# Moving root, normalization and side-network work between blocks of a four-layer conditioned stack on Trainium2

## The chip, the cores and the metric

The kernel runs on one core of one Trainium2 chip. The metric is device time in microseconds (us) for one execution; smaller is better. V below is the start of a stage's variance step on VectorE (line 367), which recurs once per chunk.

## The reference

The input x is 64 sequences of 64 tokens with 256 features (4096 tokens), with a condition vector of 256 per sequence. Four layers follow one another:

- L0: layer norm, modulation by shift and scale from the condition, attention with 16 heads of 64, gated residual; then layer norm, modulation, `gelu(h @ W1 + b1) @ W2 + b2` with 1024 hidden features, gated residual.
- L1: the same form with RMS norm, rotary attention of 16 heads of 16, and a SwiGLU network of 682 (padded to 768) hidden features.
- L2: layer norm, rotary attention, Gelu network of 1024, then a gate network `x + (gelu(v) * tanh(g)) @ W_out + b`, v and g being 512 features each from `x @ W_fc`.
- L3: a small network makes weights from the condition: `h = gelu(layernorm(cond) @ W1 + b1)`, `w = h @ W2 + b2` (16,384 columns), cut into four low-rank factors of rank 8 per sequence; then `y = gelu((x @ a1) @ b1) @ a2 @ b2 + x`.

## The kernel before, in words

x lies in SBUF for the whole run, features on partitions (2 halves, k), tokens along the free axis, and is worked through in 8 chunks of 512 tokens. The stages run one after the other with a barrier between them: attention 0, Gelu stage b0, attention 1, SwiGLU stage b1, attention 2, Gelu stage b2, gate stage c2, low-rank stage. In every stage each engine has an instruction list written out by hand; semaphores tie them together, and no engine reorders.

`feed_forward` holds b0, b1, b2 and c2. A chunk has n_m blocks of 128 hidden features: 8 in the Gelu stages, 6 in b1, 4 in c2. Matrix products are split in three (`split3`, lines 441 to 443: high part times low part, low times high, high times high), so a block's up product is 12 matmuls over two inputs in c2 and 6 otherwise, and its down product 6.

In a Gelu stage, for block m of chunk c:

- TensorE: the up product of block m+3 (at m = 0 those of 3 and 4, at m = 1 none; from m = 5 on they are blocks 0, 1 and 2 of chunk c+1, called up8, up9 and up10 here). At m = 7 then the variance matmuls (`pe_var`, lines 336 and 337) of chunk c+2. Then the down product of block m, which waits for `split_g` of block m. After it, at one m, the mean matmuls (`pe_mean`, line 344) of chunk c+2. up8 waits for HL of chunk c+1.
- ScalarE: two Gelus of block m (lines 1153 and 1154), which wait for `split_g` of block m-2; at m = 0 `act_rstd` (lines 287 to 292): a table load, Ln and Exp of the variance of chunk c+1, after which the next Gelu loads its table again; at m = 4 `act_hh` (line 296), the high part HH of H of chunk c+1; at m = 4 and 5 the square (line 278) and the high part of the sum (line 283) of chunk c+2.
- VectorE: `split_g` (line 1203, Gl = Gf - Gh); at m = 1 `dve_norm` (lines 372, 374, 376: three Newton operations; line 380 or 384: the scaling of both halves); at m = 3 `dve_d` (line 362, x minus mean of chunk c+2); at m = 4 `dve_hl` (line 388, HL = H - HH); after m = 7 `dve_v` (line 367), `split_g` of block 0 of chunk c+1, and the two residual operations (line 452).
- GpSimd: `pool_h` (lines 323 and 330: two multiplications and two additions that make H of chunk c+1), in chunk 6 two to six weight splittings of the next stage (line 206), `pool_ss` (line 312), `pool_sql` (line 316), then `residual_pool` (lines 461 and 463: x += RT).

So the chain for one chunk is: V, `act_rstd`, Newton, scaling, H, HH, HL, up8, and 30 matmuls later the variance matmuls of the next V. A chunk's work for chunk c+1 is called late, that for c+2 early. When no chunk is left, the late and early work is that of the next stage (b0: attention 1, which has no mean; b2: only the split of x).

In the gate stage (n_m = 4) TensorE does the up product of one block ahead (at m = 0 blocks 1 and 2, at m = 1 block 3, at m = 2 none, at m = 3 block 0 of the next chunk), then the down product, then `hyper.tensor`. ScalarE does Gelu and tanh (lines 1156 and 1158), then `hyper.scalar`. VectorE does `split_g` (lines 1192, 1201, 1203), then `hyper.vector`. `Hyper` is L3's small network, cut into slots s = 0, 1, 2, ...: slot 0 transposes the normalized condition, slot 1 is its first product, slots 2 to 9 are eight products with W2 (line 1873) and, in slots 3 to 6, four transposes (line 1882). `slot(c, m)` gives s = 2c at m = 1 and 2c+1 at m = 3, for TensorE, ScalarE and VectorE alike. ScalarE copies a product out (line 1904), VectorE adds the bias (lines 1935 and 1944). The layer norm of the condition (VectorE lines 1919 to 1929 with ScalarE's Sqrt, line 1891) is in slot 0.

```
s = 2 * c + {1: 0, 3: 1}.get(m, -99)
return s if s >= 0 else None
```

Of the kernel before, what the change touches and what calls it, by code (L numbers as in the profile page):

```python
# [51 lines left out]
def cond_stack_kernel(nc, io):  # L52
    ctx = ExitStack()
    with ctx:
# [179 lines left out]
        class Front:  # L234
# [132 lines left out]
                nc.vector.tensor_scalar(V1[:], self.var_bank, self.eps, None, ALU.add).then_inc(f_v.h, 1)  # L367

            def dve_norm(self, dve, c):

                dve.wait_ge(f_rs.h, self.at(f_rs, c + 1))
                nc.vector.scalar_tensor_tensor(out=V3[:], in0=V2[:], scalar=-0.5, in1=V2[:], op0=ALU.mult, op1=ALU.mult).then_inc(f_n1.h, 1)
                dve.wait_ge(f_n1.h, self.at(f_n1, c + 1))
                nc.vector.tensor_tensor(V3[:], V3[:], V1[:], ALU.mult).then_inc(f_n2.h, 1)
                dve.wait_ge(f_n2.h, self.at(f_n2, c + 1))
                nc.vector.scalar_tensor_tensor(out=V3[:], in0=V3[:], scalar=1.5, in1=V2[:], op0=ALU.add, op1=ALU.mult).then_inc(f_n3.h, 1)
                dve.wait_ge(f_n3.h, self.at(f_n3, c + 1))
                r = V3[:].unsqueeze(1).to_broadcast([P, DH, CH])
                if self.centred:
                    nc.vector.tensor_tensor(Dv[:], Dv[:], r, ALU.mult).then_inc(f_n.h, 1)  # L380
                else:
                    dve.wait_ge(f_h.h, self.at(f_h, c))
                    self.x_ready(dve, c)
                    nc.vector.tensor_tensor(Dv[:], X[:, :, tok(c)], r, ALU.mult).then_inc(f_n.h, 1)
# [651 lines left out]
        def feed_forward(st, nxt, l, bcol_in, bcol_out, off_work, hyper=None):  # L1036

            if True:
# [37 lines left out]
                def at_m(f):  # L1076

                    if not f.centred:
                        return None, None, None, 3, 4
                    return (None, 2, 3, 4, 5) if n_m == 8 else (None, 1, 2, 3, 4)  # L1080

                M_NORM, M_HH, M_HL = (1, 4, 4) if n_m == 8 else (1, 3, 3)

                with nc.Block() as block:
                    @block.sync
# [55 lines left out]
                    @block.scalar  # L1141
                    def _(act):
                        def body(c, p, more):
                            for m in range(n_m):
                                g = c * n_m + m
                                act.wait_ge(a_ps.h, a_ps.at(g + 1))
                                act.wait_ge(g_lo.h, g_lo.at(g - 1))
                                src = up_bank(0, m)[:]
                                if kind == "swiglu":
                                    nc.scalar.activation(Gf[m % 2][:], src, ACT.Silu).then_inc(g_act.h, 1)  # L1150
                                elif kind == "gelu":
                                    act.wait_ge(g_used.h, g_used.at(g - 3))
                                    nc.scalar.activation(Gf[m % 2][:], src, ACT.Gelu, bias=bias(0, m))  # L1153
                                    nc.scalar.activation(Gh[m % 4][:], src, ACT.Gelu, bias=bias(0, m)).then_inc(g_act.h, 1)  # L1154
                                else:
                                    nc.scalar.activation(Gf[m % 2][:], src, ACT.Gelu, bias=bias(0, m)).then_inc(g_act.h, 1)
                                if gate:
                                    nc.scalar.activation(Gt[m % 2][:], BK[2 + m % 2][:], ACT.Tanh, bias=bias(1, m)).then_inc(g_act.h, 1)
                                f, cc, pp = late(fr, nf, c, p, more)
                                if hyper:  # L1160
                                    hyper.scalar(act, c, m)
                                if gate:
                                    if f and m == 0:
                                        f.x_act(act, cc, pp)
                                    continue
                                if f and f.norm and m == 0:
                                    f.act_rstd(act, cc)
                                if f and f.norm and m == M_HH:
                                    f.act_hh(act, cc, pp)
                                elif f and m == M_HH:  # L1170
                                    f.x_act(act, cc, pp)
                                f, cc = early(fr, nf, c, more)
                                if f:
                                    m_xh, _, _, m_sq, m_sqh = at_m(f)
                                    if m == m_xh and not f.whole(cc):
                                        f.act_xh(act, cc)
                                    if m == m_sq:
                                        f.act_square(act, cc)
                                    if m == m_sqh:
                                        f.act_sqh(act, cc)  # L1180
                                if more == 1 and wt:
                                    wt.high(act, 1)
                        chunks(act, body, gate)

                    @block.vector
                    def _(dve):
# [20 lines left out]
                        def body(c, p, more):  # L1207
                            for m in range(n_m):
                                g = c * n_m + m
                                if m > 0:  # L1210
                                    split_g(g, m)
                                f, cc, pp = late(fr, nf, c, p, more)
                                if hyper:
                                    hyper.vector(dve, c, m)
                                if gate:
                                    if f and m == 0:
                                        f.x_dve(dve, cc, pp)
                                    continue
                                if f and f.norm and m == M_NORM:
                                    f.dve_norm(dve, cc)  # L1220
                                if f and f.norm and m == M_HL:
                                    f.dve_hl(dve, cc, pp)
                                elif f and m == M_HL:
                                    f.x_dve(dve, cc, pp)
                                f, cc = early(fr, nf, c, more)
                                if f and m == at_m(f)[2]:
                                    f.dve_d(dve, cc)
                            if not gate:
                                f, cc = early(fr, nf, c, more)
                                if f:  # L1230
                                    f.dve_v(dve, cc)
                            if more:
                                split_g((c + 1) * n_m, 0)
                            dve.wait_ge(g_used.h, g_used.at((c + 1) * n_m))
                            if gate:
                                for mo in range(DH):
                                    nc.vector.scalar_tensor_tensor(out=X[:, mo, tok(c)], in0=O2[:, mo, :], scalar=bias_cols[:, bcol_out + mo:bcol_out + mo + 1],
                                                                   in1=X[:, mo, tok(c)], op0=ALU.add, op1=ALU.add).then_inc(out_taken.h, 1)
                            else:
                                residual_dve(dve, c, l, G_M, bcol_out, O2)  # L1240
# [552 lines left out]
        class Hyper:  # L1793
# [45 lines left out]

            def slot(self, c, m):  # L1840

                s = 2 * c + {1: 0, 3: 1}.get(m, -99)
                return s if s >= 0 else None

            def tensor(self, pe, c, m):
# [37 lines left out]
                    last.then_inc(l3_tr.h, 1)  # L1883

            def scalar(self, act, c, m):
                s = self.slot(c, m)
                if s is None:
                    return
                if s == 0:
                    act.wait_ge(l3_ln.h, l3_ln.at(6))  # L1890
                    nc.scalar.activation(self.st[:, 3:4], self.st[:, 2:3], ACT.Sqrt).then_inc(l3_act.h, 1)
                    act.wait_ge(l3_pe.h, l3_pe.at(1))
                    nc.scalar.activation(self.aT[:].rearrange("p k b -> p (k b)"), S2[:, 0, 0:DH * B], ACT.Copy).then_inc(l3_act.h, 1)
                elif s == 1:
# [9 lines left out]
                    nc.scalar.activation(self.AsT[n % 2][:], S2[:, 0, :], ACT.Copy).then_inc(l3_cp.h, 1)  # L1904

            def vector(self, dve, c, m):
                s = self.slot(c, m)
                if s is None:
                    return
                st, ada, ada2, gB = self.st, self.ada, self.ada2, self.gB  # L1910
                if s == 0:
                    dve.wait_ge(l3_in.h, l3_in.at(112))
                    done = [0]

# [12 lines left out]
                    step(nc.vector.scalar_tensor_tensor(out=ada[:], in0=ada2[:], scalar=st[:, 4:5], in1=gB[:, 0], op0=ALU.mult, op1=ALU.mult))  # L1927
                    step(nc.vector.tensor_tensor(ada2[:], ada[:], gB[:, 1], ALU.add))
                    step(nc.vector.tensor_copy(st[:, 5:6], st[:, 4:5]))
                if s >= 3 and s - 3 < 4:  # L1930
                    n = s - 3
                    dve.wait_ge(l3_tr.h, l3_tr.at(n + 1))
# [234 lines left out]
```

## Time and profile before

| | |
|---|---|
| median of 3 runs (lowest, highest) | 2146.8 us (2143.79, 2148.41) |
| the profiled execution, its span | 2146.22 us, 2144.4 us |
| TensorE matmuls busy | 1917.3 us (89%) |
| VectorE, ScalarE, GpSimd busy | 1335.8, 995.1, 819.1 us |
| mean granted TensorE clock | 0.958 |
| Gelu stages | about 636 to 856 and 1714 to 1924 us |
| gate stage | about 1925 to 2109 us |

The span is the profiled execution from its first instruction to its last. Engines are named PE (TensorE matmul), PEld (TensorE weight load), DVE (VectorE), ACT (ScalarE) and POOL (GpSimd). A granted clock of 1.00 is 2.4 GHz, one of 0.50 is 1.2 GHz. Ends of matmuls are modelled: consecutive ones overlap in the record, and what counts is the distance between their starts.

### The profile page before, as it was taken

Reading aid. Unit: us, or ns where it says so; the run is one execution under the profiler, and the core shown is the slowest. Engines: PE = TensorE matmul, PEld = TensorE weight load, DVE = VectorE, ACT = ScalarE, POOL = GpSimd, SP = SyncE. Lnnn points to the kernel's source line nnn. Section 1 sums busy time; section 2 is a strip of 40 time slices with the busy share of each in tenths; the row PEclk is TensorE's granted clock in tenths of the full one; section 3 lists DMA queues with packets and bytes.
Section 4 is the critical chain, followed back from the end, with each engine's and each line's share of the span. In section 5 each row is a group of like instructions: output and inputs, shape, how many; then the busy total and the mean of one; then the engine's idle time right before and its main releaser. Section 6 shows DMA issues by size and latency. Waiting matters only on the chain. (4 is left out here: it accounts for less than half of the span.)

```text
span 2144.4 us, 44671 instructions
## 1 busy us (share of the span) xinstructions
PE 1917.3 (89%) x17318; PEld 1484.1 (69%) x17318; DVE 1335.8 (62%) x2028; ACT 995.1 (46%) x1693; POOL 819.1 (38%) x731
## 2 busy tenths in 40 slices
PE   6999999999979997788878899978999799988898
PEld 4777777877867775566666677756777677766675
DVE  4454555455545554698888577767988655554455
ACT  3433443444346665455555333324555466643222
POOL 1220211021113444677778233456778633340000
PEclk8999999999989999799998999989999999998999
DMA  5100000000020000100000000010000000003222
GB/s 192 59 2 2 2 2 2 2 2 2 2 65 1 0 0 3 43 2 3 2 1 1 27 0 0 0 40 2 2 0 2 6 25 0 0 12 101 82 70 79
DMA packets 26172, 44.97 MB, mean 21 GB/s; under 512 B 3984, under 2 KB 11984, under 8 KB 25872
## 3 DMA queue, kind: packets, MB, share of 16 engines
q1 hardware_dynamic: 24720, 42.26, 5.9%
q8 instruction: 132, 2.16, 0.4%
q10 hardware_dynamic: 1280, 0.23, 0.1%
q14 instruction: 40, 0.33, 0.1%
HBM read 36.18 MB, written 6.29 MB: 20 GB/s over the span
## 5 line engine op out<-in xcount | busy, mean ns | idle before, releaser
L1203 DVE TENSOR_TENSOR Glb<-Gfb,Ghb 128x512 fp32r<-128x512 f32 x176 | 165.2, 948 | 97.6 <-ACT Ghb L1154 95.9
L441 PE MATMUL bank<-HH,W1b 128*128 128x512 f32 x448 | 184.8, 412 | 16.1 <-PEq L1483 7.2
L323 POOL TENSOR_TENSOR Tm<-Dv,MOD 128x512 f32<-128x512 f32 x94 | 108.5, 1174 | 228.1 <-DVE Dv L380 157.2
L443 PE MATMUL bank<-HH,W1b 128*128 128x512 f32 x448 | 177.1, 395 | 0.0
L442 PE MATMUL bank<-HL,W1b 128*128 128x512 f32 x448 | 176.8, 395 | 0.0
L441 PE MATMUL O<-Ghb,W2b 128*128 128x512 f32 x352 | 143.0, 406 | 36.7 <-DVE Glb L1203 36.7
L461 POOL TENSOR_TENSOR spare<-RT 128x1 f32<-128x1 f32 x32 | 6.5, 202 | 404.3 <-DVE RT L452 404.3
L312 POOL TENSOR_TENSOR XS<-Tm 128x512 f32<-128x512 f32 x48 | 69.5, 1448 | 218.8 <-ACT Tm L278 213.9
L1360 PE MATMUL bank<-WQKa,HH 128*128 128x512 f32 x256 | 97.2, 465 | 47.5 <-DVE HL L388 26.0
L443 PE MATMUL O<-Ghb,W2b 128*128 128x512 f32 x352 | 138.0, 392 | 0.0
L442 PE MATMUL O<-Glb,W2b 128*128 128x512 f32 x352 | 137.7, 391 | 0.0
L620 PE MATMUL bank<-WV,H 128*64 128x128 f32 x2048 | 118.9, 274 | 1.9 <-ACT Q L629 1.9
L620 PEld LDWEIGHTS bank<-WV,H 128*64 128x64 f32 x2048 | 111.2, 137 | 13.3 <-issue 13.2
L1634 ACT ACTIVATE PTa<-bank 128x512 f32<-128x512 f32 x128 | 69.5, 593 | 102.5 <-PE bank L1514 100.2
L441 PEld LDWEIGHTS bank<-HH,W1b 128*128 128x128 f32 x448 | 85.8, 192 | 41.4 <-issue 17.8
L647 DVE COPY VP<-bank 128x512 f32<-128x512 f32 x32 | 22.1, 692 | 146.2 <-PE bank L620 146.2
L441 PEld LDWEIGHTS O<-Ghb,W2b 128*128 128x128 f32 x352 | 66.2, 188 | 67.5 <-DVE Glb L1203 54.9
L441 PE MATMUL bank<-HH,WQK 128*128 128x512 f32 x256 | 106.9, 418 | 3.8 <-DVE HL L388 3.8
L1153 ACT ACTIVATE Gfb<-bank,bias_cols 128x512 f32<-128x512 f32 x128 | 87.9, 686 | 45.8 <-PE bank L443 37.3
L836 ACT ACTIVATE PT<-bank 128x512 f32<-128x512 f32 x64 | 38.3, 598 | 147.7 <-PE bank L741 147.6
L330 POOL TENSOR_TENSOR H<-Tm,MOD 128x512 f32<-128x512 f32 x94 | 98.6, 1069 | 11.8 <-POOL Tm L323 10.6
L443 PE MATMUL bank<-HH,WQK 128*128 128x512 f32 x256 | 101.0, 395 | 0.0
(259 smaller groups left out, 5211.7 us busy)
## 6 DMA issues: line engine op xcount, KB each, us to landing
w<-l_w_dram SPq DMA_DIRECT2D x33, 256.0 KB, 3.4
X<-xT_dram SPq DMA_DIRECT2D x16, 256.0 KB, 6.7
out_dram<-XO SPq DMA_DIRECT2D x8, 512.0 KB, 2.8
wm<-w_mods_dram SPq DMA_DIRECT2D x4, 768.0 KB, 5.3
W2b_f<-l_w_dram SPq DMA_DIRECT2D x11, 256.0 KB, 5.1
WQK_f<-l_wqk_dram SPq DMA_DIRECT2D x8, 256.0 KB, 8.9
W1b_0f<-l_w_dram SPq DMA_DIRECT2D x8, 256.0 KB, 3.7
wm<-w_mods_dram SPq DMA_DIRECT2D x4, 384.0 KB, 6.5
```

The source lines that it names most:

```text
L312: nc.gpsimd.tensor_tensor(XS[:], Tm[:, 0], Tm[:, 1], ALU.add).then_inc(f_ss.h, 1)
L323: nc.gpsimd.tensor_tensor(Tm[:, k].rearrange("p (b t) -> p b t", t=T), Dv[:, k].rearrange("p (b t) -> p b t", t=T), m, ALU.mult).then_inc( ...
L330: last = nc.gpsimd.tensor_tensor(H32[p][:, k].rearrange("p (b t) -> p b t", t=T), Tm[:, k].rearrange("p (b t) -> p b t", t=T), m, ALU.add)
L441: nc.tensor.matmul(out, w_lo_ap, x_hi, start=first, stop=False)
L442: nc.tensor.matmul(out, w_hi_ap, x_lo, start=False, stop=False)
L443: return nc.tensor.matmul(out, w_hi_ap, x_hi, start=False, stop=last)
L620: last = nc.tensor.matmul(BK[hf][h2 * T:(h2 + 1) * T, b * P:(b + 1) * P], H32[p][:, k, bb * T:(bb + 1) * T], WV[:, k, h2, jj:jj + 2, :], s ...
L836: nc.scalar.activation(PT[(j + 1) % 2][:].rearrange("p t q -> p (t q)"), TRA[:], ACT.Copy).then_inc(pt_sb.h, 1)
L1153: nc.scalar.activation(Gf[m % 2][:], src, ACT.Gelu, bias=bias(0, m))
L1203: nc.vector.tensor_tensor(Gl[m % gb][:], gf, Gh[m % gb][:].bitcast(F32), ALU.subtract).then_inc(g_lo.h, 1)
L1360: last = nc.tensor.matmul(QKB[:], (HH, HL)[xp][p][:, k, t * P:(t + 1) * P], WQK[wp][:, k], start=(i == 0 and k == 0), stop=(i == 2 and k = ...
L1634: nc.scalar.activation(PT[:, 4 * i:4 * i + 4].rearrange("p r q -> p (r q)"), bank[:], ACT.Copy).then_inc(pt_sb.h, 1)
```

## The change

In stages with 8 blocks: `act_rstd` goes from m = 0 to m = 2, the Newton operations and the scaling (now two functions) from m = 1 to m = 2, `pe_mean` from 2 to 3, `dve_d` from 3 to 4, `dve_hl` from 4 to 5, the square from 4 to 5 and the sum's high part from 5 to 6; where the early work has no mean, the square goes from 3 to 5 and the high part from 4 to 6. `act_hh` stays at m = 4. b1 keeps its places. In the gate stage TensorE issues slot 2c at m = 2 of chunk c (was 1) and slot 2c+1 at m = 0 of chunk c+1 (was 3 of chunk c); ScalarE and VectorE take slot 2c at m = 3 and slot 2c+1 at m = 2 of chunk c+1. The condition's layer norm and its Sqrt stay at chunk 0, m = 1. Waits, tiles and instructions are the same.

```
-                        return None, None, None, 3, 4
-                    return (None, 2, 3, 4, 5) if n_m == 8 else (None, 1, 2, 3, 4)
-
-                M_NORM, M_HH, M_HL = (1, 4, 4) if n_m == 8 else (1, 3, 3)
+                        return (None, None, None, 5, 6) if n_m == 8 else (None, None, None, 3, 4)
+                    return (None, 3, 4, 5, 6) if n_m == 8 else (None, 1, 2, 3, 4)
+
+                M_RSTD, M_NEWTON, M_NORM, M_HH, M_HL = (2, 2, 2, 4, 5) if n_m == 8 else (0, 1, 1, 3, 3)
...
-                                if f and f.norm and m == 0:
+                                if f and f.norm and m == M_RSTD:
                                     f.act_rstd(act, cc)
...
+                                if f and f.norm and m == M_NEWTON:
+                                    f.dve_newton(dve, cc)
                                 if f and f.norm and m == M_NORM:
-                                    f.dve_norm(dve, cc)
+                                    f.dve_scale(dve, cc)
...
             def slot(self, c, m):
 
-                s = 2 * c + {1: 0, 3: 1}.get(m, -99)
+                s = 2 * c + {2: 0, 0: -1}.get(m, -99)
+                return s if s >= 0 else None
+
+            def after(self, c, m):
+
+                s = 2 * c + {3: 0, 2: -1}.get(m, -99)
                 return s if s >= 0 else None
...
             def scalar(self, act, c, m):
-                s = self.slot(c, m)
+                if (c, m) == (0, 1):
+                    act.wait_ge(l3_ln.h, l3_ln.at(6))
+                    nc.scalar.activation(self.st[:, 3:4], self.st[:, 2:3], ACT.Sqrt).then_inc(l3_act.h, 1)
+                s = self.after(c, m)
                 if s is None:
                     return
                 if s == 0:
-                    act.wait_ge(l3_ln.h, l3_ln.at(6))
-                    nc.scalar.activation(self.st[:, 3:4], self.st[:, 2:3], ACT.Sqrt).then_inc(l3_act.h, 1)
...
             def vector(self, dve, c, m):
-                s = self.slot(c, m)
-                if s is None:
-                    return
                 st, ada, ada2, gB = self.st, self.ada, self.ada2, self.gB
-                if s == 0:
+                if (c, m) == (0, 1):
...
+                s = self.after(c, m)
+                if s is None:
+                    return
```

## Rows read from the trace of the kernel before

**Rows 1.** The page's first part: busy time, share, instructions.

```profile
PE 1917.3 (89%) x17318; PEld 1484.1 (69%) x17318; DVE 1335.8 (62%) x2028; ACT 995.1 (46%) x1693; POOL 819.1 (38%) x731
```

**Rows 2.** Windows, b0, chunks 1, 6 and 7: bounds, length, busy times, clock, DMA, GB/s.

```profile
667.08:693.38 26.30, 24.64 (x103) 18.99 (x102) 15.02 (x18) 17.57 (x24) 10.34 (x8) 1.00 0.00 0
...
798.58:826.44 27.86, 23.79 (x99) 18.00 (x98) 14.06 (x17) 16.87 (x25) 13.13 (x10) 1.00 0.00 1
826.44:853.31 26.87, 20.75 (x86) 15.45 (x84) 15.86 (x19) 13.50 (x20) 13.47 (x20) 1.00 0.00 1
```

**Rows 3.** Timeline of PE, b0 chunk 1: start, length, instruction, idle before and releaser.

```profile
671.89 0.39 PE L442 MATMUL O<-Glb,W2b 128*128 128x512 f32 x1
672.12 0.39 PE L443 MATMUL O<-Ghb,W2b 128*128 128x512 f32 x1
...
673.29 0.50 PE L441 MATMUL O<-Ghb,W2b 128*128 128x512 f32 x1 [0.78 <-DVE Glb L1203]
...
677.21 0.50 PE L441 MATMUL O<-Ghb,W2b 128*128 128x512 f32 x1 [0.88 <-DVE Glb L1203]
```

**Rows 4.** Timeline of DVE, the same chunk.

```profile
667.08 0.69 DVE L367 TENSOR_SCALAR V<-S 128x512 f32<-128x512 f32 x1 [3.44 <-PE S L337]
...
668.67 1.41 DVE L452 SCALAR_TENSOR_TENSOR RT<-O,bias_cols,MOD 128x512 f32<-128x512 f32 x2 [0.30 <-PE O L443]
671.72 1.52 DVE L1203 TENSOR_TENSOR Glb<-Gfb,Ghb 128x512 fp32r<-128x512 f32 x1 [1.64 <-ACT Ghb L1154]
673.16 0.68 DVE L372 SCALAR_TENSOR_TENSOR V<-V 128x512 f32<-128x512 f32 x1
...
675.33 1.23 DVE L380 TENSOR_TENSOR Dv<-Dv,V 128x1024 f32<-128x1024 f32 x1
676.47 2.14 DVE L1203 TENSOR_TENSOR Glb<-Gfb,Ghb 128x512 fp32r<-128x512 f32 x2
...
683.85 1.22 DVE L388 TENSOR_TENSOR HL<-H,HH 128x1024 fp32r<-128x1024 f32 x1
```

**Rows 5.** Timeline of POOL, the same chunk.

```profile
670.30 2.39 POOL L463 TENSOR_TENSOR X<-X,RT 128x1024 f32 x1
676.76 2.75 POOL L323 TENSOR_TENSOR Tm<-Dv,MOD 128x512 f32<-128x512 f32 x2 [4.07 <-DVE Dv L380]
679.83 2.04 POOL L330 TENSOR_TENSOR H<-Tm,MOD 128x512 f32<-128x512 f32 x2 [0.33 <-POOL Tm L323]
```

**Rows 6.** Timeline of ACT, the same chunk.

```profile
669.12 1.28 ACT L1153 ACT_TABLE_LOAD   x1
...
681.91 1.06 ACT L296 ACTIVATE HH<-H 128x1024 fp32r<-128x1024 f32 x1 [3.40 <-POOL H L330]
```

**Rows 7.** Timeline, b2 chunk 6: V, POOL's weight splittings, the first load of up8.

```profile
1876.94 0.69 DVE L367 TENSOR_SCALAR V<-S 128x512 f32<-128x512 f32 x1 [3.46 <-PE S L337]
...
1891.79 3.54 POOL L206 TENSOR_TENSOR W1c<-W1c_0f,W1c 128x512 fp32r<-128x512 f32 x2
...
1894.23 0.19 PEld L441 LDWEIGHTS bank<-HH,W1b 128*128 128x128 f32 x1 [0.48 <-DVE HL L388]
```

**Rows 8.** Waits in the gate stage (total, times, longest); PE's timeline, chunk 4.

```profile
PE O L441 <- DVE Glc L1203: 18.5, 6, 4.9
...
2049.93 0.50 PE L441 MATMUL O<-Ghc,W2c 128*128 128x512 f32 x1 [2.58 <-DVE Glc L1203]
```

**Rows 9.** Windows: after a gap in b0 chunk 6, after two in the gate stage.

```profile
816.30:820.00 3.70, 3.12 (x12) 2.01 (x12) 2.87 (x2) 2.68 (x6) 2.50 (x2) 1.00 0.00 0
...
1947.00:1951.50 4.50, 4.48 (x11) 3.52 (x12) 1.68 (x3) 0.00 (x0) 0.00 (x0) 0.50 0.26 92
...
2050.50:2053.90 3.40, 3.40 (x10) 2.61 (x9) 1.12 (x2) 0.00 (x0) 0.00 (x0) 0.50 0.03 6
```

**Rows 10.** Timeline of ACT, gate stage, chunks 0 and 1.

```profile
1938.87 0.20 ACT L1891 ACTIVATE st<-st 64x1 f32<-64x1 f32 x1 [2.60 <-DVE st L1924]
...
1968.60 0.60 ACT L1904 ACTIVATE AsT<-S 128x512 f32<-128x512 f32 x1 [8.77 <-PE S L1873]
```

More of the change, by code:

```diff
@@ L369, in dve_norm, with dve_newton @@
             def dve_norm(self, dve, c):
+                self.dve_newton(dve, c)
+                self.dve_scale(dve, c)
+            def dve_newton(self, dve, c):
                 dve.wait_ge(f_rs.h, self.at(f_rs, c + 1))
@@ L376, in dve_norm, with dve_scale @@
                 nc.vector.scalar_tensor_tensor(out=V3[:], in0=V3[:], scalar=1.5, in1=V2[:], op0=ALU.add, op1=ALU.mult).then_inc(f_n3.h, 1)
+            def dve_scale(self, dve, c):
                 dve.wait_ge(f_n3.h, self.at(f_n3, c + 1))
```

## The prediction

> **What bounds the kernel now.** The page's busy shares come first: TensorE has 89% against 62% for VectorE [rows 1], so time is lost where TensorE waits in a dense stage, or where a chain returns on itself once a chunk. Windows from V to V in b0 give the chunk's period: 26.30 us at full clock in chunks 1 to 5 of both Gelu stages, 27.86 in chunk 6 of b0 and 26.87 in its chunk 7 to the end of the residual [rows 2]. In TensorE's timeline product matmuls start 0.23 apart though each is recorded as 0.39 long [rows 3]; a start at 0.78 and one at 0.88 after the recorded end of the one before are thus 0.94 and 1.04 late, with 0.11 more each, as the first after a pause is 0.11 slower. That is 2.2 us a chunk. Both wait for `split_g`: of block 1, since ScalarE ran the root at m = 0 and its Gelu came late, and of block 2, since VectorE had the norm ahead of it [rows 4]. TensorE is the bound otherwise, so a chunk without pauses would take 24.1.
>
> In the gate stage the waits say that the down product waits 18.5 us in six waits for `split_g` [rows 8]; five are of 2.58 to 4.93, one in each of chunks 0 to 4. The ScalarE copy that takes out a product stands there with 8.77 idle ahead of it, waiting for the product, and block 2's Gelu is queued behind it [rows 10]. After each of the five pauses the clock is at 0.50 for 3.4 to 4.5 us, with 10 or 11 matmuls in it [rows 9].
>
> **The gate stage.** Nothing is added. Pauses: after the change block 2's Gelu is issued ahead of the take, and its VectorE work too; the product is asked for a block later. TensorE has up3, down1 and down2 between slot 2c+1's product and its take, and an up product of the next chunk behind slot 2c's. So I take the pauses of chunks 1 to 4 as gone: 18.5 less 0.6 for the sixth and less 4.93 for chunk 0 leaves 13.0. In chunk 0 Sqrt and its table change stay ahead of block 2's Gelu: Sqrt ends at 1939.07 [rows 10], a table load of 1.28 [rows 6] and five operations of about 0.6 each end at 1943.4, against 1942.1 when TensorE is through; the pause shrinks from 4.93 to about 1.5, which saves 3.4. Clock: ten matmuls at half rate cost 0.2 more each; the overlapping records make it eight to ten a pause, 1.6 to 2.0, in all 8.4. Sum: 13.0 + 3.4 + 8.4 = 24.8; I take 24.5. It is covered by VectorE and ScalarE, which are idle half the time here; a slot's bias addition at m = 2 behind block 2's `split_g` could delay block 3's by 1.2, which TensorE's 4 us of work hide. The SyncE queue issues the loads and the write-outs in the same order; the last product moves from chunk 4 to chunk 5, with two chunks of cover behind it. Bounds: 0 pauses closed in chunk 0 and the clock staying low there gives 19; 27 if its pause closes.
>
> **The Gelu stages, one chunk in steady state.** I follow the chain from V = 0. dve_v and `split_g` of block 0 end at 1.3. Block 2's Gelus can start only then, since they reuse its buffer; two of them end at 2.6. Table load 1.28, Ln and Exp 1.3: the root is there at 5.3, against 3.1 before. VectorE: the residual ends at 3.0 (before 668.67 + 1.41 - 667.08) [rows 4], splits of blocks 1 and 2 follow at once. GpSimd's x += RT takes 2.39 [rows 5] and before ran from 3.2 to 5.6; the split that met it was recorded with 1.52 instead of 0.69 and ended 0.55 after it [rows 4]. Now two splits stand in front of it, so it slides to about 4.2 to 6.6, and the first Newton operation, which has both inputs in SBUF, ends at 6.6 + 0.55 = 7.1. Before it ended at 6.76. So the norm is not later by the two blocks of its move but by 0.35: TensorE's blocks pass faster, VectorE's chain stays.
>
> The Trainium skill (SBUF — State Buffer, section "Who interferes with whom") states that a VectorE operation with two SBUF inputs and a GpSimd one that reads SBUF take the shared ports for a whole instruction, whoever issues first. By this rule, the trace agrees (0.55 after the end, not a slower rate), the addition delays Newton; without it Newton would end at 6.0 and the chunk be about 1.1 shorter than in my sum.
>
> From there: scaling ends at 9.8 (before 676.56, 9.48), H at 15.15 (before 679.83 + 2.04 = 681.87, 14.8) [rows 4, 5]. HH starts on ScalarE at once [rows 6]. Now comes what the move of `dve_hl` costs. Before, HL stood behind `split_g` of block 4 and ended at 683.85 + 1.22 = 685.07, 3.2 after H [rows 4]. Now it stands behind that of block 5, whose Gelus are behind HH: HH to the next Gelu 0.97, second Gelu 0.57 later and 0.68 long, split 0.61, HL 1.22: 4.1 after H, V + 19.3. up8 waits for HL. Before, up8 started at V + 18.8 (26.30 less 7.5: 32 starts of 0.228 and the tail of 0.4) with TensorE the late one; with its two pauses gone TensorE asks for it at 16.6. It stands 2.7 us. From HL to the next V it is 0.05 + 0.11 + 30 x 0.228 + 0.23 + 0.44 = 7.7, so the period is 26.95: 0.65 longer than before. The two pauses turn into one larger one at up8. Five chunks in two stages: +6.5. Chunk 0 has no x += RT: Newton comes 0.7 earlier, HL only 0.3 later than TensorE's old pace allows, so -0.3 a stage, -0.6.
>
> **The ends of the stages.** b0 chunk 6 has no mean and its square no longer stands at m = 3 in front of block 4's Gelus: HL ends at 19.1 instead of 19.8 and the pauses behind it go: -1.3. Chunk 7: block 4 runs freely, blocks 5 and 6 wait for ScalarE's HH and for GpSimd's sums: -1.0. b2 chunk 6: GpSimd splits six pieces of the gate's weights right behind H, two in 3.54 with a VectorE operation between them [rows 7]. Before, HL met the end of one and up8 started at 1894.23, V + 17.3. Now block 5's split and HL each meet one and lose about 1.2: HL at 21.6, +4.2 (bounds +2.5 and +5), and a pause of 6.6 at which the clock surely falls, +1.5. Sum: -2.3 + 5.7 = +3.4.
>
> **The clock at up8.** A pause of 2.1 to 2.4 in b0 chunk 6 left it at 1.00 [rows 9]; one of 2.58 in the gate stage was followed by 0.50 [rows 8, 9], but there 1.9 us of products with few columns in use (line 1873) went ahead of the pause. Mine is 2.7 with dense work on both sides. A fall costs 8 matmuls x 0.2 = 1.6, all of it on the chain. Bounds over ten chunks: 0 and +16. By duration it is nearer to the row that fell, by surroundings to the one that held; I take three of ten, +5.
>
> **Sum.** -24.5 + 6.5 - 0.6 + 3.4 + 5 = -10.2 on a profiled execution of 2146.22 us (span 2144.4 and 1.8 around it), which is 0.6 under the median. Predicted: 2146.8 - 10.2, about 2136.5. 0.2% is 4.3 us, about what a measurement of this kernel can tell from no change.
>
> **The rivals.**
> - *The clock holds* in all ten chunks: 5 less, 2131.5. Same chain; part of my range.
> - *The clock falls at every up8*: +11 on my sum, 2147.5. For it: 2.58 fell. Against: 2.1 to 2.4 among dense work held.
> - *The slower side: the clock falls at every up8 and stays low as long as after the first pause of the gate stage* (4.5 us at 0.50 [rows 9], 2.2 a chunk) or longer, up to the 7 us until the next variance matmuls (3.3 a chunk): 2131.5 + 22 to 33, so 2153 to 2164. It makes the kernel slower from 1.95 a chunk. Against: that fall had an idle stretch of 4.93 before it.
> - *Newton isn't held up by x += RT*, if the two don't exclude each other there: its first operation ends at 6.0, the period is 25.85, so 11 us less: 2125.5. Against: the split of 1.52.
> - *The pauses really close*, HL in time at 16.6: 24.1 a chunk, 12 x 2.2 = 26 less than before, 2096. It needs HL 2.7 earlier than the sum of its steps; nothing speaks for that.
> - *The gate stage gains little*, for a new wait (a slot's transposes behind the copy of the slot before, or VectorE's addition in front of block 3): a gain of 12 instead of 24.5, 2149. Against: a copy has a down product's 1.37 of cover.
>
> **How the numbers follow.** My forecast with zero to five falls (2131 to 2140) 0.55; clock falls at most chunks 0.15; Newton earlier 0.13; pauses close 0.03; gate gains little 0.08; slower by the long falls 0.06. Below 2142.5 lie nearly all of the forecast and of the cases that gain more, and a third of the falling clock: faster 0.75. Slower (over 2151.1) are the long falls, half of the gate case and a tenth of the falls: 0.11. Same: 0.14. The range takes in the early Newton without falls (2121) and most of the falling clock: 2120 to 2146; the likeliest case's own is 2129 to 2142.
>
> **What the profile after would show.** Right: V to V 26.8 to 27.1 in chunks 2 to 5; one pause of 2.5 to 2.9 per chunk at line 441 of `bank<-HH,W1b`, released by HL, and none released by Glb; Ln at V + 3.9; the first Newton operation recorded longer than 0.68; HL 4.1 after H. In the gate stage waits for Glc below 3 us in all and clock 1.00 from chunk 1 on. Wrong: period under 26, or over 28 (the clock); HL at the old distance from H; waits for As or AsT behind which a Gelu stands. My prediction is wrong if the GpSimd addition doesn't slide as I say, or if the gate stage has a wait I don't see.

## The result, and the profile after

The changed kernel takes 2137.89 us (median of 6 runs, 2133.79 to 2141.33) against 2146.37 us (2142.52 to 2148.87, 6 runs) before: ratio 0.996, 95% interval 0.9944 to 0.9975. The prediction was 2136.5, faster: 10.2 us less on a base of 2146.8, against a measured 8.5 between the two medians. The profiled span went from 2144.4 to 2133.0, 11.4 less.

The page's first line, beside [rows 1]: the same instructions, with VectorE and GpSimd recorded as busy for longer. The first Newton operation goes from 34.5 to 47.9 us over the whole run (VectorE's splits lose 7.8), GpSimd's x += RT from 76.8 to 83.0. I read the longer records as time in which the two hold each other up; experiments 5 and 8 test that for the Newton operations.

```profile
PE 1912.0 (90%) x17318; PEld 1488.2 (70%) x17318; DVE 1342.3 (63%) x2028; ACT 995.0 (47%) x1693; POOL 832.6 (39%) x731
```

Windows of b0: chunks 1, 2 and 6, and chunk 7 to the end of its residual, columns as in [rows 2].

```profile
664.79:691.61 26.82, 24.34 (x103) 19.07 (x102) 15.48 (x18) 17.34 (x24) 11.46 (x8) 1.00 0.00 0
691.61:719.88 28.27, 25.76 (x103) 20.14 (x102) 15.47 (x17) 16.16 (x23) 11.43 (x8) 0.94 0.00 0
...
801.79:831.11 29.32, 25.27 (x99) 20.29 (x98) 14.30 (x17) 16.16 (x23) 14.04 (x10) 0.88 0.00 1
831.11:856.69 25.58, 20.29 (x86) 15.45 (x84) 16.15 (x19) 13.63 (x19) 14.53 (x20) 1.00 0.00 1
```

Six of the ten steady chunks take 26.8; four take 28.3, and those have a stretch at a lower clock. TensorE's timeline around up8 of b0 chunk 2, where [rows 3] had two small pauses earlier in the chunk:

```profile
707.94 0.39 PE L449 MATMUL O<-Ghb,W2b 128*128 128x512 f32 x1
710.84 0.80 PE L447 MATMUL bank<-HH,W1b 128*128 128x512 f32 x1 [2.51 <-DVE HL L394]
...
713.14 0.63 PE L449 MATMUL bank<-HH,W1b 128*128 128x512 f32 x1
713.57 0.58 PE L447 MATMUL O<-Ghb,W2b 128*128 128x512 f32 x1
713.98 0.40 PE L448 MATMUL O<-Glb,W2b 128*128 128x512 f32 x1
```

There is one pause a chunk, released by HL. It is 2.90 from start to start, so 2.67 late, since starts are 0.23 apart otherwise; the record shows it as 2.51 of idle time. After it starts are 0.43 apart until 713.98. In chunk 1 the pause was as long (2.48 recorded) and they stay 0.23 apart. VectorE's timeline of b0 chunk 1, for [rows 4]:

```profile
664.79 0.69 DVE L367 TENSOR_SCALAR V<-S 128x512 f32<-128x512 f32 x1 [3.94 <-PE S L337]
...
670.07 1.73 DVE L376 SCALAR_TENSOR_TENSOR V<-V 128x512 f32<-128x512 f32 x1 [1.09 <-ACT V L292]
...
673.28 1.23 DVE L386 TENSOR_TENSOR Dv<-Dv,V 128x1024 f32<-128x1024 f32 x1
...
682.12 0.69 DVE L1209 TENSOR_TENSOR Glb<-Gfb,Ghb 128x512 fp32r<-128x512 f32 x1 [0.83 <-ACT Ghb L1160]
682.73 1.22 DVE L394 TENSOR_TENSOR HL<-H,HH 128x1024 fp32r<-128x1024 f32 x1
```

And GpSimd's, for [rows 5]:

```profile
668.39 2.86 POOL L469 TENSOR_TENSOR X<-X,RT 128x1024 f32 x1
674.71 2.75 POOL L323 TENSOR_TENSOR Tm<-Dv,MOD 128x512 f32<-128x512 f32 x2 [3.46 <-DVE Dv L386]
677.79 2.05 POOL L330 TENSOR_TENSOR H<-Tm,MOD 128x512 f32<-128x512 f32 x2 [0.33 <-POOL Tm L323]
```

The first Newton operation, 0.68 long before, is recorded with 1.73 and ends 0.55 after x += RT does (671.80, 671.25). HL ends at 683.95, V + 19.2, behind block 5's split. In b2 chunk 6, for [rows 7], HL takes 2.28 among GpSimd's weight splittings and ends at V + 21.2:

```profile
1902.77 2.28 DVE L394 TENSOR_TENSOR HL<-H,HH 128x1024 fp32r<-128x1024 f32 x1
```

The gate stage, for [rows 8]: TensorE's wait for Glc in total, ScalarE's wait for a product (total, times, longest), and TensorE's one large pause, in chunk 0.

```profile
PE O L447 <- DVE Glc L1209: 2.6, 2, 2.0
ACT AsT L1918 <- PE S L1886: 10.6, 4, 3.3
...
1955.83 0.50 PE L447 MATMUL O<-Ghc,W2c 128*128 128x512 f32 x1 [2.03 <-DVE Glc L1209]
```

ScalarE's wait was 37.5 us in four times before. The prediction named such a wait with a Gelu behind it as a sign of being wrong: it is there four times, but TensorE does not wait behind it: its two waits for Glc are the one of 2.03 in chunk 0, ahead of any product, and one of 0.55 in the last chunk.

The two spans as a ledger (V to V, the last chunks to the residual):

| part | before | after | difference | predicted |
|---|---|---|---|---|
| chunks 1 to 5 of b0 and b2 | 263.00 | 274.13 | +11.1 | +6.5 and +5 for the clock |
| chunk 0 of both | 81.33 | 80.77 | -0.6 | -0.6 |
| b0 chunk 6 | 27.86 | 29.32 | +1.5 | -1.3 |
| b0 chunk 7 | 26.87 | 25.58 | -1.3 | -1.0 |
| b2 chunk 6 | 26.14 | 31.45 | +5.3 | +5.7 |
| from b2's last residual to the end | 223.64 | 200.06 | -23.6 | -24.5 |
| stages with no edit | | | -3.9 | 0 |
| sum | | | -11.4 | -10.2 |

Nothing is edited in the last but one row. The ten kernels below are alike up to b0 and have its first V between 627.3 and 633.2, so I read that row as scatter from one execution to the next.

### The profile page after: what moved, and what is told of

Read it like the earlier page. It is cut to its first block and busy times, and to the rows that moved or that the text cites. A ratio compares the mean times of both kernels' runs of the same rounds, so it can differ in the third digit from the quotient of the medians.

```text
span 2133.0 us, 44671 instructions
## 1 busy us (share of the span) xinstructions
PE 1912.0 (90%) x17318; PEld 1488.2 (70%) x17318; DVE 1342.3 (63%) x2028; ACT 995.0 (47%) x1693; POOL 832.6 (39%) x731
## 5 line engine op out<-in xcount | busy, mean ns | idle before, releaser
L447 PE MATMUL bank<-HH,W1b 128*128 128x512 f32 x448 | 189.4, 423 | 53.7 <-DVE HL L394 38.3
L1209 DVE TENSOR_TENSOR Glb<-Gfb,Ghb 128x512 fp32r<-128x512 f32 x176 | 157.4, 908 | 76.5 <-ACT Ghb L1160 74.8
L449 PE MATMUL bank<-HH,W1b 128*128 128x512 f32 x448 | 180.0, 402 | 0.0
L467 POOL TENSOR_TENSOR spare<-RT 128x1 f32<-128x1 f32 x32 | 11.4, 356 | 406.2 <-DVE RT L458 406.2
L296 ACT ACTIVATE HH<-H 128x1024 fp32r<-128x1024 f32 x48 | 50.7, 1055 | 136.0 <-POOL H L330 129.2
L447 PE MATMUL bank<-HH,WQK 128*128 128x512 f32 x256 | 106.8, 417 | 4.0 <-DVE HL L394 4.0
L448 PEld LDWEIGHTS bank<-HL,W1b 128*128 128x128 f32 x448 | 87.9, 196 | 20.7 <-issue 3.4
```

The source lines that it names most:

```text
L296: nc.scalar.activation(HH[p][:], H32[p][:], ACT.Copy).then_inc(f_hh.h, 1)
L447: nc.tensor.matmul(out, w_lo_ap, x_hi, start=first, stop=False)
L448: nc.tensor.matmul(out, w_hi_ap, x_lo, start=False, stop=False)
L449: return nc.tensor.matmul(out, w_hi_ap, x_hi, start=False, stop=last)
L1209: nc.vector.tensor_tensor(Gl[m % gb][:], gf, Gh[m % gb][:].bitcast(F32), ALU.subtract).then_inc(g_lo.h, 1)
```

## The experiments

The kernel before had medians of 2145.6, 2145.6 and 2147.2 us beside the three groups of kernels.

**1 and 2. Each half of the change alone.** First the gate stage's edit with the Gelu places of before (shown), then the reverse.

```
-M_RSTD, M_NEWTON, M_NORM, M_HH, M_HL = (2, 2, 2, 4, 5) if n_m == 8 else ...
+M_RSTD, M_NEWTON, M_NORM, M_HH, M_HL = (0, 1, 1, 4, 4) if n_m == 8 else ...   # and at_m as before
```

> The kernel before with the gate stage's part of the change alone. My theory (the gate gain is its own and the Gelu part costs): 23 to 25 us less than the kernel before, about 2122, with the Gelu stages' periods at 26.30 as before. Rival (the two parts help each other, or the Gelu stages gave a share of the 8.5 us): 5 to 15 us less.

> The kernel before with the Gelu stages' part alone. My theory: 14 to 17 us more than the kernel before, about 2161, period 26.8 in chunks without a fall of the clock. Rival (the move of root and norm pays): equal to before or faster.

Gate only: 2121.71 us (2118.76 to 2124.59, 4 runs), 0.9886 (0.9862 to 0.991). Gelu only: 2159.49 us (2157.7 to 2166.0, 5 runs), 1.0068 (1.0044 to 1.0091). The halves are of opposite sign: about -24 and +14. A Gelu chunk of the first kernel has the period of before:

```profile
666.92:693.22 26.30, 24.66 (x103) 18.99 (x102) 15.03 (x17) 17.56 (x24) 10.33 (x8) 1.00 0.00 1
```

**3. HL back to block 4**, all else as changed.

```
-M_RSTD, M_NEWTON, M_NORM, M_HH, M_HL = (2, 2, 2, 4, 5) if n_m == 8 else ...
+M_RSTD, M_NEWTON, M_NORM, M_HH, M_HL = (2, 2, 2, 4, 4) if n_m == 8 else ...
```

> The changed kernel with dve_hl back at m = 4, all else as changed. My theory (up8 waits for HL only because it stands behind split_g of block 5): HL ends 2.3 after H, at V + 17.4, the pause at up8 shrinks from 2.7 to under 1 us, the period is 25.1, the clock stays up; 24 to 30 us less than the changed kernel, about 2110. Rival (the chain is held up earlier, at the root or at x += RT, and up8 waits all the same): within 5 us of the changed kernel.

2107.94 us (2103.75 to 2110.51, 4 runs), 0.9816 (0.9789 to 0.9842). Its period and VectorE's HL in that chunk:

```profile
666.15:691.59 25.44, 24.62 (x103) 19.00 (x102) 14.71 (x18) 16.33 (x23) 10.76 (x8) 1.00 0.00 1
```

```profile
682.33 1.22 DVE L394 TENSOR_TENSOR HL<-H,HH 128x1024 fp32r<-128x1024 f32 x1 [4.40 <-ACT HH L296]
```

HL ends at V + 17.4 instead of 19.2. This one place costs 30 us; with it back, the other later places of the Gelu stages (root, norm and the work for chunk c+2) are 14 us better than those of before (2107.94 against kernel 1's 2121.71). The period is 0.3 over what I expected: x - mean, behind HL, now makes the down product of block 5 wait for its split (0.51 by the idle time of TensorE's weight loads).

**4. Root and Newton in block 1** on top of it: (1, 1, 2, 4, 4).

> As e3_hl_at_4, with root and Newton operations at m = 1 and the scaling at m = 2. My theory (the rest of the chain is the root's wait for block 2's Gelus): scaling ends near V + 8.3 instead of 9.8, HL at V + 16, up8 no longer waits, period 24.1 to 24.5, 6 to 10 us less than e3_hl_at_4. Rival (split_g of block 2 now stands behind Newton and the pause comes back there): no gain over e3_hl_at_4, a pause at O<-Ghb released by Glb.

2102.51 us (2102.28 to 2102.81, 4 runs), 0.9793 (0.977 to 0.9815): 5.4 us below the last, not 6 to 10, with a period of 25.2 or 25.5, not 24.1 to 24.5. VectorE and GpSimd in b0 chunk 3:

```profile
723.22 0.68 DVE L376 SCALAR_TENSOR_TENSOR V<-V 128x512 f32<-128x512 f32 x1
723.94 2.78 DVE L378 TENSOR_TENSOR V<-V,V 128x512 f32<-128x512 f32 x1
726.75 0.69 DVE L380 SCALAR_TENSOR_TENSOR V<-V,V 128x512 f32<-128x512 f32 x1
```

```profile
723.31 2.85 POOL L469 TENSOR_TENSOR X<-X,RT 128x1024 f32 x1
```

The root comes earlier, but x += RT catches the second Newton operation instead of the first, and again releases it 0.55 after its own end. My expectation had forgotten it. The rival's pause is there too, at block 2's down product behind Glb (0.25 or 0.52 recorded), though not its "no gain".

**5. x += RT made small**, all else as changed. In the Gelu stages this kernel adds 4 of a chunk's 512 columns and leaves out the rest of the residual addition; it is there for its timing alone.

```
-nc.gpsimd.tensor_tensor(X[:, :, tok(c)], X[:, :, tok(c)], RT[:], ALU.add).then_inc(x_added.h, 1)
+nc.gpsimd.tensor_tensor(X[:, :, bass.ds(c * CH, 4)], X[:, :, bass.ds(c * CH, 4)], RT[:, :, 0:4], ALU.add).then_inc(x_added.h, 1)
```

> The changed kernel, in which the Gelu stages' x += RT adds 4 of the 512 columns only, so most of the residual addition there is left out. Theory of the prediction: the first Newton operation (1.73 us after the change, against 0.69 alone) is held by x += RT, which runs next to it; without it the norm, H, HH and HL come 1.0 to 1.1 us earlier, the pause ahead of up8 shrinks from 2.9 to about 1.8 us, and the period of the steady chunks goes from 26.82 to 25.7 to 25.9 us; with ten of them and fewer falls of the granted clock the kernel takes 2120 to 2128 us. Rival: x += RT holds nothing that sets the end (the wait for ScalarE's root sets Newton's start and the length of its first operation is its own), the period stays at 26.8 and the time at 2135 to 2140 us.

2115.28 us (2109.35 to 2121.25, 4 runs), 0.9855 (0.9819 to 0.9892). VectorE's and GpSimd's timelines, and the window:

```profile
672.26 0.69 DVE L376 SCALAR_TENSOR_TENSOR V<-V 128x512 f32<-128x512 f32 x1 [1.08 <-ACT V L292]
```

```profile
670.59 0.66 POOL L470 TENSOR_TENSOR X<-X,RT 128x8 f32 x1
```

```profile
666.98:692.78 25.80, 24.35 (x103) 19.08 (x102) 14.45 (x17) 17.34 (x24) 9.24 (x8) 1.00 0.00 1
```

The operation has its 0.69 again, ends at V + 6.0 and the period is 1.02 shorter, as the theory has it. The Trainium skill (SBUF — State Buffer, section "Who interferes with whom") calls the contention of the two engines an exclusive lock on a shared pair of ports; this pair of runs agrees: the operation ended after the addition instead of running beside it, and of the 1.04 that it lost the period gives back 1.02. The time is 5 us under the expectation: the pause ahead of up8 is 1.6 (1.45 to 1.47 recorded), the clock falls in no steady chunk, and the expectation had kept some of those falls.

**6. The pause filled** with eight products that nobody reads, all else as changed; the chain to HL stays.

```
+f, cc = early(fr, nf, c, more) if not gate else (None, None)
+if f and n_m == 8 and m == 5:
+    f.free_var(f, pe, cc)
+    for i in range(8):
+        nc.tensor.matmul(VBK, W1[0][0][:, 0, 0:P], HH[p][:, 0], start=True, stop=True)
```

> The changed kernel with eight more 128x512 products of TensorE ahead of up8 in the Gelu stages' chunks, about 1.8 us of work written to a bank nobody reads, so that the pause there shrinks without the chain that ends in HL changing. Theory: TensorE waits for HL, so added work in the pause costs nothing: the period of the steady chunks stays at 26.82 us, and because the pause is then about 1 us, the granted clock falls in none of them; the four chunks at 28.26 go to 26.82 (5.8 us less), chunk 6 of the first stage loses part of its fall (0 to 2 us less), and the kernel takes 2129 to 2133 us. Rival A: TensorE's amount of work sets the period, each of the 12 chunks grows by up to 1.8 us, and the time is 2150 to 2160 us. Rival B: the clock falls for another reason than the pause, the long chunks stay, and the time is 2136 to 2140 us.

2131.72 us (2128.47 to 2134.47, 5 runs), 0.9939 (0.9918 to 0.996). TensorE's timeline at up8, and the windows of b0 chunks 1 and 6:

```profile
685.15 1.98 PE L1130 MATMUL S<-HH,W1b 128*128 128x512 f32 x8
687.80 0.50 PE L447 MATMUL bank<-HH,W1b 128*128 128x512 f32 x1 [0.68 <-DVE HL L394]
```

```profile
668.58:695.42 26.84, 26.16 (x111) 20.58 (x110) 15.49 (x17) 17.32 (x24) 11.44 (x8) 1.00 0.00 1
...
802.84:829.52 26.68, 24.41 (x107) 19.82 (x106) 14.40 (x16) 16.05 (x23) 14.12 (x10) 1.00 0.00 0
```

More work, and 6 us less time. TensorE was not what set the period: 1.8 us of products a chunk cost 0.02. And it is the pause that lets the clock fall, since with it filled all ten steady chunks take 26.8 to 26.9. In b0 chunk 6 a pause of 2.27 (recorded) is left, the clock holds and the chunk is 2.64 shorter than in the changed kernel.

**7. x - mean behind split 5**, on top of kernel 4: at_m from (None, 3, 4, 5, 6) to (None, 3, 5, 5, 6).

> The kernel with the root and Newton in block 1, the scale in block 2 and HH and HL in block 4 (2102.5 us), and x - mean moved from behind split 4 to behind split 5 in the Gelu stages. Theory: x - mean, 1.2 us long, stands between HL and split 5, and the down products of block 5 wait 0.5 us for split 5 in each chunk; moved, that pause goes and nothing takes its place, because the squares and the variance have over 3 us of slack: the period goes from 25.3 to about 24.8 us, and the kernel takes 2096 to 2099 us. Rival: the period is TensorE's own work and the chain to HL, the pause ahead of up8 takes over what the other gives, and the time stays within 2 us of 2102.5; or x - mean now holds split 6 or the squares and the variance, and the time is 2103 to 2110 us.

2107.33 us (2101.81 to 2109.89, 4 runs), 0.9813 (0.9783 to 0.9843), the period 25.51 or 25.78. By TensorE's weight loads the 0.51 at block 5 goes, and block 6 waits for 0.81:

```profile
742.61 0.19 PEld L447 LDWEIGHTS O<-Ghb,W2b 128*128 128x128 f32 x1 [0.81 <-DVE Glb L1209]
```

The square waits for x - mean on ScalarE, and block 6's Gelus are queued behind the square. The squares had slack; what stands behind them had none. The rival's second half holds. The two medians' intervals overlap; it is the period, 0.3 longer in every steady chunk, that shows the loss.

**8. x += RT at the chunk's end**, on top of kernel 4. At the end of each chunk, after the sums of squares, GpSimd now issues the addition of the chunk before; the last chunk's own follows it.

```
 f.pool_sql(pool, cc)
 ...
+if n_m == 8:
+    if not isinstance(c, int) or c > 0:
+        residual_pool(pool, c - 1)
+    if not more:
+        nxt.fills(pool)
+        residual_pool(pool, c)
+    return
 ...
 residual_pool(pool, c)
```

> The kernel with the root and Newton in block 1, the scale in block 2 and HH and HL in block 4 (2102.5 us), and GpSimd's x += RT moved in the Gelu stages from the start of a chunk to its end, behind the sums of squares. Theory: x += RT holds Newton's second operation (2.78 us against 0.69 alone); moved, Newton ends 2.1 us earlier, the pauses of 0.67 us at the down product of block 2 and of 0.36 us at up8 close, V is held up by 0 to 0.4 us at the chunk's end, and the period falls from 25.2 to 25.5 to 24.3 to 24.7 us: 2091 to 2096 us. Rival: x += RT holds as much at its new place (the splits of blocks 6 and 7 and V), the period stays at 25.2 to 25.6 and the time at 2100 to 2105 us.

2086.55 us (2079.07 to 2089.14, 4 runs), 0.9705 (0.9678 to 0.9731): better than both kernels, and 4 us under the expectation. VectorE's timeline and the window of b0 chunk 3:

```profile
714.79 0.69 DVE L376 SCALAR_TENSOR_TENSOR V<-V 128x512 f32<-128x512 f32 x1
715.51 0.69 DVE L378 TENSOR_TENSOR V<-V,V 128x512 f32<-128x512 f32 x1
716.23 0.69 DVE L380 SCALAR_TENSOR_TENSOR V<-V,V 128x512 f32<-128x512 f32 x1
```

```profile
711.27:735.31 24.04, 24.04 (x103) 19.16 (x102) 13.49 (x18) 16.02 (x24) 10.33 (x8) 1.00 0.00 0
```

TensorE is busy for the whole 24.04, the 24.1 that the prediction gave for a chunk without pauses. Only with nothing left on the chain in front of it is TensorE the bound. V was not held up, and none of the waits for Glb or HL is left.

**9 and 10. The gate edit's two parts.** In kernel 9 the products are issued a block later, as changed, but taken out in the block of their issue; in kernel 10 they are issued where they were before, but taken out a block later.

```
 # 9, in after():            s = 2 * c + {2: 0, 0: -1}.get(m, -99)
 # 10, in slot() and after(): {1: 0, 3: 1}  and  {2: 0, 0: -1}
```

> The changed kernel, in which the gate stage's small-network products are issued a block later as changed, but ScalarE and VectorE take each out at the block of its issue, ahead of the next block's Gelu and split, as before the change. Theory A: the product's new place alone does it, because an up product of 2.7 us now stands between it and the down product that waits; waits for Glc stay under 4 us in all and the time is within 4 us of the changed kernel's, 2134 to 2142 us. Theory B: the take-out ahead of the Gelu is what stalled TensorE; five or more waits of over 1.5 us stay, 10 us or more of the gate's 23.6 us gain is lost, and the time is 2147 to 2158 us.

> The changed kernel, in which the gate stage's products are issued where they were before the change (blocks 1 and 3), and only the taking out stands behind the next block's Gelu and split. Theory A: the new place of the product is needed, the down product of block 2 still waits in most chunks: 10 us or more of the gate's gain is lost, 2147 to 2158 us. Theory B: either half of the edit is enough, since with the take-out behind block 2's Gelu the down product of block 2 waits for nothing of the small network: waits for Glc under 4 us in all, 2134 to 2142 us. I hold B for the likelier here, and A of the run before for the likelier there: the two halves would then each give nearly the whole gain.

Products later: 2155.22 us (2150.33 to 2156.32, 10 runs), 1.0037 (1.0026 to 1.0048). Taken out later: 2138.18 us (2131.2 to 2145.56, 10 runs), 0.9957 (0.9941 to 0.9972), the same as the whole change. From b2's last residual to the end it is 217.0 and 199.7 us, against 223.6 before and 200.1 changed. TensorE in kernel 9, in chunk 1, and the total of its waits for Glc in kernel 10:

```profile
1972.72 0.80 PE L447 MATMUL bank<-HH,W1c 128*128 128x512 f32 x1 [2.71 <-ACT Gtc L1164]
...
1986.95 0.50 PE L447 MATMUL O<-Ghc,W2c 128*128 128x512 f32 x1 [0.82 <-DVE Glc L1209]
...
PE O L447 <- DVE Glc L1209: 2.4, 2, 1.8
```

I had expected an up product of 2.7 us to cover the take-out in kernel 9. But the up product needs the bank that the next block's Gelu and tanh empty, and these stand behind the take-out as well: the cover itself waited, 2.71 here and 2.21 in each of the next two chunks. Kernels 9 and 10 take out at the same blocks (2, and 0 of the next chunk); they differ only in where the product is issued, and lie 17 us apart. So no place by itself is the gain, but the distance: with a block between a product's issue and its take-out, so that the take-out stands behind the next block's tiles, the whole gain is there, at the product's old place (kernel 10) as at its new one (the changed kernel). Product and take-out moved by a block together, in kernel 9, give 6.6 of the 23.6 us.

## Why the prediction was right, and where a step missed

- **The gate stage.** Predicted -24.5, measured -23.6. The waits went from 18.5 to 2.6 (16.4 predicted, 15.9 measured). The rest, 7.7, I put down to the clock (8.4 in the prediction's sum); it is 1.00 from chunk 1 on. The pause of chunk 0 shrank to 2.03, not 1.5. The account named the right queue (block 2's Gelu behind the take), but counted on the product's later place as cover too. Kernel 10 has the whole gain without it, and in kernel 9 the up product that was to be the cover waited itself.
- **The steady chain.** Its steps: first Newton operation V + 7.0 (7.1 predicted), H + 15.05 (15.15), HL + 19.2 (19.3), pause 2.67 (2.7), period 26.82 (26.95). That x += RT holds Newton is shown by experiment 5 from the one side and by 8 from the other; that HL behind block 5's split is the cost, by 3. The rival of a Newton not held up gave 25.85 for its period, and with the hold taken away it is 25.80. Without falls of the clock the ten chunks cost 5.3 us, where the sum had 6.5. The 0.55 between the end of x += RT and that of the held operation came from a single row and recurs in the changed kernel and in kernel 4.
- **The clock at up8.** Three of ten falls were taken, four came, at 1.45 instead of 1.6: +5.8 for +5. Which chunks fall stays open: pauses equal to 0.03 us fell in chunk 2 and not in 1. In the changed kernel and in kernels 2 and 10 it is chunks 2 and 5 of both stages, in kernel 9 it is chunk 3 in b0 instead of those two. The evidence that the prediction weighed, a pause in b0 chunk 6 at which the clock held, was one row, and it did not repeat: in kernel 1 the clock falls 1.3 us after the same pause (1.77 recorded in both), and that chunk takes 28.63 instead of 27.86. That three of ten came so near was in part luck.
- **b0 chunk 6: this step failed.** "The pauses behind it go: -1.3", and it was +1.5. The chain was right, for HL ends at V + 18.9 (19.1 predicted), and with the clock held the chunk takes 26.68, which is -1.2. What is missing is the pause: this chunk has no mean products, so TensorE is at up8 1.8 us earlier than in a steady chunk and stands there for 4.05 us (recorded), and it comes out at half clock. The prediction priced such a fall in ten chunks and in b2 chunk 6 and left out this one; it costs 2.64, by the same chunk of kernel 6. TensorE's timeline and the window:

```profile
816.35 0.39 PE L449 MATMUL O<-Ghb,W2b 128*128 128x512 f32 x1
820.78 0.80 PE L447 MATMUL bank<-HH,W1b 128*128 128x512 f32 x1 [4.05 <-DVE HL L394]
```

```profile
819.40:826.30 6.90, 5.51 (x13) 4.37 (x14) 3.48 (x4) 4.60 (x8) 3.28 (x2) 0.53 0.00 0
```

- **Cancellation.** The medians are 8.5 us apart, 10.2 were predicted. The profiled pair is 11.4 apart, but 3.9 of that lies outside the edits, so that its agreement with the sum is luck. The edited parts alone sum to -7.5, near the medians' difference; of the 2.7 missing, b0 chunk 6 is 2.8, and the other parts miss by 0.9 or less each and nearly cancel. In the steady chunks a smaller period and one more fall of the clock cancel as well.

## What to carry to other kernels

Where a chain returns on itself once a chunk, moving its steps past TensorE's small pauses buys nothing unless the end of the chain moves forward too: follow it to the step that TensorE waits for, and count what is queued ahead of each step on its own engine, an operation of another engine on shared ports included. Take a side product out a block after its issue, behind the next tile's work, not ahead of it, and ask of any cover whether it waits for the same queue. A pause priced in one chunk has to be priced in the odd chunks as well, where missing work makes it longer.

## What the runs showed of the hardware

- A GpSimd addition next to VectorE operations with two SBUF inputs: its record grows from 2.39 to 2.86 when a VectorE operation was still running at its start, and the VectorE operation that meets it grows from 0.69 to 1.73 (one issued 1.7 us after the addition) or 2.78 (one issued 0.6 after it). Both end about 0.55 after the addition. Behind weight splittings HL took 2.28 for 1.22.
- The granted clock went to 0.50 behind pauses of 2.48 to 2.51 us in four of ten steady chunks, behind those of 4.05 and 6.34 in the two chunks 6, and in no steady chunk with a pause of 1.47 or less (all as recorded idle time). A pause of 2.27 in b0 chunk 6 left it at 1.00 (experiment 6) and so did one of 2.68 in b0 chunk 7 of the changed kernel, yet it fell behind 2.03 in the gate stage's chunk 0 and behind 1.77 in b0 chunk 6 of kernel 1. Length alone doesn't sort them.
- A fall at up8 costs 1.45 us, and adding 1.8 us of unread products a chunk ahead of up8 was a net gain of 6 us.
